# Context and k0 ahead of mask and dense weight in a fused decoder layer

**Profile.** How to read it: one execution, slowest core, us unless ns; L and a number is a source line. 1 busy time by engine, 2 the same in 40 slices (tenths; PEclk the granted TensorE clock), 3 DMA queues, 4 the chain that set the end, 5 groups by cost and what they waited for, 6 DMA issues and landing times.

```text
span 110.4 us, 2061 instructions; the slowest of 8 cores (106.7 to 110.4 us)
## 1 busy us (share of the span) xinstructions
PE 103.2 (94%) x520; PEld 77.2 (70%) x520; DVE 84.9 (77%) x160; ACT 58.4 (53%) x135; POOL 25.7 (23%) x25
## 2 busy tenths in 40 slices
PE   4969999999999999999999999899999999998880
PEld 4967794445454888856787878688887878687850
DVE  1323970665977999999999999999989997976541
ACT  4020200022017949994997999496598995721200
POOL 0100000020444004842880107002960202000100
PEclk9998559999999999999999999999999999999997
DMA  2978999999999999999999999999300000000002
GB/s 62 201 192 324 324 323 321 312 355 361 335 329 353 350 288 319 306 315 341 344 341 362 335 319 346 316 347 312 130 7 6 0 0 0 0 0 0 12 0 95
DMA packets 8229, 24.80 MB, mean 225 GB/s; under 512 B 917, under 2 KB 1557, under 8 KB 8218
## 3 DMA queue, kind: packets, MB, share of 16 engines
q1 hardware_dynamic: 8074, 24.53, 68.3%
q10 hardware_dynamic: 144, 0.13, 0.4%
HBM read 24.40 MB, written 0.26 MB: 223 GB/s over the span
## 4 chain that ended last, share of the span: by engine, by line
PE 74%; DMA 7%; issue 6%; DVE 5%; ACT 3%; SPq 1%; DVEq 0%; ACTq 0%
PE proj L419 16%; DMA w_mask_sb<-w_mask 7%; PE wo_ps L424 6%; PE proj L424 5%; PE score_ps L489 5%; PE proj L428 5%; PE proj L425 5%; PE wo_ps L425 5%; PE wo_ps L428 5%; PE turn_ps L410 4%; PE score_ps L383 3%; PE o_ps L365 3%; PE o_ps L524 2%; PE prob_ps L509 2%; DVE block_sum L698 1%
## 5 line engine op out<-in xcount | busy, mean ns | idle before, releaser
L666 DVE TENSOR_TENSOR w_lo<-raw,w_hi 128x1024 fp32r<-128x1024 f32 x30 | 38.2, 1294 | 1.4 <-ACT w_hi L569 1.3
L569 ACT ACTIVATE w_hi<-raw 128x1024 fp32r<-128x1024 f32 x30 | 30.5, 1052 | 0.0
L898 POOL TENSOR_TENSOR rot<-by_cos,by_sin 128x512 f32<-128x512 f32 x10 | 18.0, 1796 | 27.5 <-DVE by_sin L786 27.5
L424 PE MATMUL wo_ps<-w_hi,oT_hi 128*128 128x512 f32 (+1 forms) x32 | 13.1, 410 | 0.4 <-DVE oT_lo L666 0.4
L365 PE MATMUL o_ps<-idle 128*128 128x128 f32 x52 | 11.2, 399 | 1.5 <-DVE idle L825 1.5
L569 ACT ACTIVATE xT<-turn_ps 128x512 f32<-128x512 f32 (+1 forms) x3 | 1.6, 526 | 20.6 <-PE turn_ps L410 16.2
L620 ACT ACTIVATE probs<-capped,minus_max 128x64 f32<-128x64 f32 x32 | 10.7, 338 | 3.0 <-DVE row_inv L809 2.4
L428 PE MATMUL wo_ps<-w_lo,oT_hi 128*128 128x512 f32 (+1 forms) x32 | 12.1, 379 | 0.0
L425 PE MATMUL wo_ps<-w_hi,oT_lo 128*128 128x512 f32 (+1 forms) x32 | 12.1, 379 | 0.0
L365 PEld LDWEIGHTS o_ps<-idle 128*128 128x128 f32 x52 | 10.3, 301 | 2.2 <-issue 2.2
L419 PE MATMUL proj<-raw,ctxT_sb 128*128 128x512 f32 x24 | 11.1, 592 | 0.0
(11 more groups left out here) (131 smaller groups left out, 168.4 us busy)
## 6 DMA issues: line engine op xcount, KB each, us to landing
raw<-wq SPq DMA_DIRECT2D x16, 512.0 KB, 18.3
raw<-wo SPq DMA_DIRECT2D x16, 512.0 KB, 18.7
raw<-wk SPq DMA_DIRECT2D x4, 512.0 KB, 15.2
raw<-wv SPq DMA_DIRECT2D x4, 512.0 KB, 18.1
w_mask_sb<-w_mask SPq DMA_DIRECT2D x4, 256.0 KB, 8.0
w_attn_sb<-w_attn SPq DMA_DIRECT2D x4, 256.0 KB, 8.8
x_sb<-x SPq DMA_DIRECT2D x1, 256.0 KB, 2.5
ctxT_sb<-ctxT SPq DMA_DIRECT2D x1, 256.0 KB, 5.1
```

Source lines behind the costliest of these rows:

```text
L424: pe.matmul(bank, hi(c), w_hi[:, m, c, cols], start=first and c == 0, stop=False)
L569: return act.activation(dst, src, ACT.Copy)
L666: return tt(dst, value, hi.bitcast(F32), ALU.subtract)
L898: pool.tensor_tensor(rot[:, n % 2, :, :], by_cos[:, u % 2, :, :], by_sin[:, u % 2, :, :], ALU.add).then_inc(rope_added, 1)
```

**Starting point.**

| | before |
|---|---|
| time, median of 3 runs | 111.8 us (111.09 to 112.16) |
| the profiled execution | 112.02 us, span of its slowest core (core 0) 110.4 us |
| spans of the 8 cores | 106.7 to 110.4 us |
| busy on core 0: TensorE (PE), VectorE (DVE), ScalarE (ACT), GpSimd (POOL) | 103.2, 84.9, 58.4, 25.7 us |
| core 0 from 20.0 to 101.4 us: PE busy, DVE busy | 80.6 of 81.4 us, 73.1 of 81.4 us |
| DMA, core 0 | 24.80 MB; by slices of 2.76 us: 62, 201, 192, 324, 324, 323, 321, 312, ... GB/s, ending at 78 us |
| first mask tile read by VectorE, cores 4 and 0 | 8.9 and 10.5 us |

**Task.**

```python
# L0_attn: a linear layer whose 32x32 blocks are kept where the mask block has a nonzero sum
bm = mask.reshape(Nb, 32, Kb, 32).sum(axis=(1, 3)) > 0
w = (weight.reshape(Nb, 32, Kb, 32) * bm[:, None, :, None]).reshape(N, K)
x = x + einsum('bsk,nk->bsn', layernorm(x), w) + bias
# L0_xattn: 32 query heads, 8 key/value heads of 128; keys and values come from the context
q, k, v = layernorm(x) @ Wq, ctx @ Wk, ctx @ Wv
q, k = (t * cos[pos] + rotate_half(t) * sin[pos] for t in (q, k))
scores = where(mask == 0, -1e9, q @ k.T / sqrt(128))
x = x + (softmax(scores) @ v) @ Wo
# L0_ffn: 4 experts of rank 16, the best 2 per token, gates by softmax over the two
logits = flat @ Wr.T
topk_vals, topk_idx = jax.lax.top_k(logits, 2)
gates = softmax(sparse)
x = x + sum_e gates_e * (flat @ A_e.T) @ B_e * 4
```

**Change tried.**

- k0 is loaded ahead of bias and masks; the step k0 stands ahead of the fills, v0 ahead of the second turn of x; four groups of warm steps between are gone.
- q1 and k1 are split into rounded halves; values and probabilities stay whole, and the attended product is one float32 product for three rounded ones.
- The rotary table is fetched by an indirect DMA from the positions, for four one-hot products; a rotation reads its swapped half in one instruction.
- The experts' router differences are formed ahead, and their product gives all 16 logit differences.
- KEEP_WARM goes from (3, 1) to (1, 1).

Cut to its core:

```diff
 C_IDENT = 0
 C_BLOCKS = C_IDENT + P
-C_IOTA = C_BLOCKS + P
-C_TRIL = C_IOTA + POS_CH
-C_ROPE = C_TRIL + EXPERTS * EXPERTS
-C_ALL = C_ROPE + POS_CH * HEAD_DIM
-
-
-KEEP_WARM = (3, 1)
+C_AHEAD = C_BLOCKS + P
+C_ALL = C_AHEAD + EXPERTS * EXPERTS
+
+
+NO_LESS = 2.0e-38
+
...
-TILES = [tile(t) for t in "k0 q0 q1 v0 q2 q3 q4 o0 k1 v1 q5 o1 q6 o2 o3 q7 o4 o5 o6 o7".split()]
-SPLIT = [t for t in TILES if "%s%d" % t in "q2 q3 q4 o0 v1 q5 o1 q6 o2 o3 q7 o4 o5 o6 o7".split()]
-
-PROJ = [tile(t) for t in "k0 q0 q1 v0 q2 q3 q4 k1 v1 q5 q6 q7".split()]
+TILES = [tile(t) for t in "k0 v0 q0 q1 q2 k1 q3 q4 v1 o0 q5 o1 q6 o2 q7 o3 o4 o5 o6 o7".split()]
+SPLIT = [t for t in TILES if "%s%d" % t in "q1 q2 k1 q3 q4 v1 o0 q5 o1 q6 o2 q7 o3 o4 o5 o6 o7".split()]
+
+PROJ = [tile(t) for t in "k0 v0 q0 q1 q2 k1 q3 q4 v1 q5 q6 q7".split()]
 ROPE = [t for t in PROJ if t[0] != "v"]
 TURNED = ROPE
 VALUES = [t for t in PROJ if t[0] == "v"]
@@ -86,45 +85,43 @@
 HI_SLOTS = 4
 
 LOADS = """
-    x ctx con mask0 bias mask1 mask2 mask3 attn0 attn1 attn2 attn3 k0 pos rope q0 smask ar q1 v0 q2 q3
-    q4 o0 k1 v1 q5 o1 q6 o2 o3 q7 o4 o5 o6 o7 bT
+    x ctx con k0 bias mask0 mask1 mask2 mask3 attn0 attn1 attn2 attn3 v0 q0 smask ar q1 q2 k1 q3 q4 v1
+    o0 q5 o1 q6 o2 q7 o3 o4 o5 o6 bT o7
 """
 
 
 PE_ORDER = """
-    warm:14 bias:0 warm:5 turn:x0 fill:0 warm:4 fill:1 warm:3 dense:0 dense:1 dense:2 dense:3 half:k0.0
-    half:k0.1 turn:x1 table:0 half:q0.0 half:q0.1 half:q1.0 half:q1.1 turn:k0 half:v0.0 turn:q0 half:v0.1
-    scores:0 half:q2.0 half:q2.1 turn:q1 half:q3.0 half:q3.1 scores:1 half:q4.0 turn:q2 turn_a:0 half:q4.1
-    half:k1.0 turn:q3 scores:2 turn_probs:0 half:k1.1 attend:0 turn_probs:1 scores:3 half:v1.0 turn:q4 half:v1.1
-    half:o0.0 attend:1 turn_probs:2 half:o0.1 turn:k1 half:q5.0 half:q5.1 attend:2 turn_probs:3 half:o1.0
-    scores:4 half:o1.1 half:q6.0 turn:q5 half:o2.0 half:q6.1 scores:5 attend:3 half:q7.0 half:q7.1 turn:q6
-    half:o2.1 turn_probs:4 scores:6 half:o3.0 turn:q7 turn_probs:5 attend:4 half:o3.1 scores:7 turn_probs:6
-    attend:5 half:o4.0 half:o4.1 attend:6 half:o5.0 turn_probs:7 half:o5.1 attend:7 half:o6.0 half:o6.1
-    half:o7.0 half:o7.1
+    warm:14 bias:0 warm:5 turn:x0 half:k0.0 half:k0.1 fill:0 fill:1 dense:0 dense:1 dense:2 dense:3 half:v0.0
+    half:v0.1 turn:x1 half:q0.0 half:q0.1 half:q1.0 half:q1.1 turn_a:0 turn:k0 half:q2.0 turn:q0 half:q2.1
+    half:k1.0 half:k1.1 turn:q1 scores:0 half:q3.0 scores:1 turn:q2 half:q3.1 half:q4.0 turn:k1 half:q4.1
+    scores:2 turn_probs:0 half:v1.0 turn:q3 attend:0 half:v1.1 scores:3 half:o0.0 turn_probs:1 turn:q4 half:q5.0
+    attend:1 half:o0.1 scores:4 half:q5.1 half:q6.0 turn_probs:2 half:o1.0 half:q6.1 attend:2 turn_probs:3
+    half:q7.0 turn:q5 half:o1.1 scores:5 half:q7.1 half:o2.0 attend:3 turn:q6 half:o2.1 turn_probs:4 scores:6
+    half:o3.0 attend:4 turn:q7 half:o3.1 scores:7 turn_probs:5 half:o4.0 attend:5 turn_probs:6 half:o4.1
+    half:o5.0 attend:6 turn_probs:7 half:o5.1 attend:7 half:o6.0 half:o6.1 half:o7.0 half:o7.1
 """
 ACT_ORDER = """
-    context_hi:0 copy:x0 copy:x1 copy_hi:0 cosines:0 copy:k0 hi:q2.0 copy:q0 hi:q2.1 values_hi:v0 hi:q3.0
-    hi:q3.1 copy:q1 hi:q4.0 exp:0 hi:q4.1 hi:o0.1 hi:o0.0 copy_a:0 copy:q2 exp:1 hi:v1.0 copy_probs:0 copy:q3
...
+    context_hi:0 copy:x0 values:v0 copy_hi:0 copy:x1 hi:q1.0 hi:q1.1 hi:q2.0 hi:q2.1 copy:k0 hi:k1.0 hi:k1.1
+    hi:q3.0 copy:q0 hi:q3.1 hi:q4.0 copy_a:0 copy:q1 hi:q4.1 hi:v1.0 copy:q2 exp:0 exp:1 hi:v1.1 copy:k1 hi:o0.0
...
 DVE_ORDER = """
-    stats:0 context_lo:0 apply:0 blocks:0 blocks:1 blocks:2 blocks:3 masked:0 masked:1 masked:2 masked:3
-    add_x1:0 stats:1 positions:0 apply:1 onehots:0 sines:0 rope:k0 scale:0 rows_lo:0 rope:q0 center_a:0 rope:q1
-    lo:q2.0 prepare_cap:0 lo:q2.1 cap:0 values_lo:v0 lo:q3.0 lo:q3.1 max:0 rope:q2 lo:q4.0 rope:q3 lo:q4.1 cap:1
-    max:1 lo:o0.0 sum:0 rope:q4 lo:o0.1 cap:2 sum:1 max:2 probs_lo:0 lo:v1.0 rope:k1 lo:v1.1 probs_lo:1 cap:3
-    sum:2 attended_lo:0 max:3 lo:q5.0 lo:o1.0 values_lo:v1 lo:o1.1 lo:q5.1 sum:3 probs_lo:2 attended_lo:1
-    lo:q6.1 rope:q5 lo:q6.0 lo:o2.0 cap:4 max:4 attended_lo:2 lo:o2.1 lo:o3.0 lo:q7.0 probs_lo:3 rope:q6 lo:q7.1
-    cap:5 max:5 sum:4 lo:o4.1 rope:q7 attended_lo:3 sum:5 cap:6 probs_lo:4 max:6 lo:o3.1 lo:o4.0 sum:6
-    probs_lo:5 attended_lo:4 lo:o5.0 cap:7 max:7 attended_lo:5 probs_lo:6 lo:o5.1 sum:7 lo:o6.0 attended_lo:6
-    probs_lo:7 lo:o6.1 lo:o7.0 attended_lo:7 lo:o7.1
+    stats:0 blocks:0 blocks:1 apply:0 positions:0 blocks:2 blocks:3 masked:0 masked:1 context_lo:0 masked:2
+    masked:3 rope:k0 add_x1:0 stats:1 apply:1 prepare_cap:0 scale:0 center_a:0 rows_lo:0 lo:q1.0 lo:q1.1 rope:q0
+    lo:q2.0 rope:q1 lo:q2.1 lo:k1.0 lo:k1.1 rope:q2 lo:q3.0 lo:q3.1 cap:0 rope:k1 lo:q4.0 max:0 cap:1 max:1
+    lo:q4.1 lo:v1.0 sum:0 rope:q3 rope:q4 lo:v1.1 lo:o0.0 cap:2 sum:1 attended_lo:0 max:2 cap:3 lo:q5.0 max:3
+    lo:o0.1 lo:q5.1 lo:q6.0 sum:2 lo:o1.0 lo:o1.1 cap:4 attended_lo:1 lo:q6.1 sum:3 rope:q5 lo:q7.0 max:4
+    rope:q6 lo:q7.1 lo:o2.0 attended_lo:2 cap:5 sum:4 lo:o2.1 max:5 rope:q7 lo:o3.0 attended_lo:3 lo:o3.1 cap:6
+    sum:5 lo:o4.0 max:6 attended_lo:4 lo:o6.0 lo:o4.1 sum:6 cap:7 max:7 lo:o5.0 attended_lo:5 lo:o5.1 sum:7
+    attended_lo:6 lo:o6.1 lo:o7.0 attended_lo:7 lo:o7.1
 """
 POOL_ORDER = """
-    rstd:0 rstd:1 add:k0 add:q0 add:q1 add:q2 add:q3 normalise:0 normalise:1 add:q4 add:k1 normalise:2
-    normalise:3 add:q5 add:q6 normalise:4 add:q7 normalise:5 normalise:6 normalise:7
+    rstd:0 gather:0 add:k0 rstd:1 add:q0 add:q1 add:q2 add:k1 normalise:0 add:q3 add:q4 normalise:1 normalise:2
+    normalise:3 add:q5 add:q6 normalise:4 apart:0 add:q7 normalise:5 normalise:6 normalise:7
 """
...
+def rotary_factors():
+
     exponent = np.arange(0, HEAD_DIM, 2, dtype=np.float32) / np.float32(HEAD_DIM)
     inv_freq = (np.float32(1.0) / np.power(np.float32(THETA), exponent)).astype(np.float32)
     angle = np.arange(MAX_POS, dtype=np.float32)[:, None] * inv_freq[None, :]
-    table = np.concatenate([np.cos(angle), np.sin(angle)], axis=1).astype(np.float32)
-    c[:, C_ROPE:C_ALL] = table.reshape(POS_CH, P, HEAD_DIM).transpose(1, 0, 2).reshape(P, -1)
-    return c
+    cos, sin = np.cos(angle), np.sin(angle)
+    return np.concatenate([cos, cos, -sin, sin], axis=1).astype(np.float32)
 
...
-            def table(_):
-                pe.wait_ge(d_rope, 16)
-                pe.wait_ge(hot_done, POS_CH)
-                pe.wait_ge(w_masked, CH)
-                for c in range(POS_CH):
-                    mm = pe.matmul(wo_ps[:, 0:HEAD_DIM], onehot[:, c, :], con[:, C_ROPE + c * HEAD_DIM:C_ROPE + (c + 1) * HEAD_DIM],
-                                   start=c == 0, stop=c == POS_CH - 1)
-                mm.then_inc(table_filled, 1)
...
             def attend(g):
-                pe.wait_ge(p_lo_done, g + 1)
-                pe.wait_ge(v_lo_done, nth(DVE_ORDER, "values_lo", ("v", g // (KV_HEADS // KV_HALVES))))
+                pe.wait_ge(p_copied, g + 1)
+                pe.wait_ge(v_copied, nth(ACT_ORDER, "values", ("v", g // (KV_HEADS // KV_HALVES))))
                 if g:
                     pe.wait_ge(o_copied, g)
                     if ("o", g - 1) in SPLIT:
@@ -519,18 +502,15 @@
                 half_v, col = divmod(g * HEAD_DIM, BANK)
                 for b in range(CORE_BATCHES):
                     rows = slice(b * SEQ, (b + 1) * SEQ)
-                    dst = o_ps[:, b, 0:SC_W]
-                    hi, lo = (a[rows, half_v, col:col + HEAD_DIM] for a in (v_hi, v_lo))
-                    pe.matmul(dst, hi, pT_hi[rows, g % 2, :], start=True, stop=False)
-                    pe.matmul(dst, hi, pT_lo[rows, g % 2, :], start=False, stop=False)
-                    mm = pe.matmul(dst, lo, pT_hi[rows, g % 2, :], start=False, stop=True)
+                    mm = pe.matmul(o_ps[:, b, 0:SC_W], v[rows, half_v, col:col + HEAD_DIM], pT[rows, g % 2, :],
+                                   start=True, stop=True)
                 mm.then_inc(attended, 1)
...
+            pe.wait_ge(set_apart, 1)
             for c in range(CH):
                 if c % 2 == 0:
                     pe.wait_ge(x2_copied, c // 2 + 1)
-                mm = pe.matmul(score_ps[:, 0:EXPERTS], xT[:, c, :], arT[:, c, ER:], start=c == 0, stop=c == CH - 1)
+                mm = pe.matmul(score_ps[:, 0:EXPERTS * EXPERTS], xT[:, c, :], apart[:, c, :], start=c == 0, stop=c == CH - 1)
...
-            def cosines(_):
-                act.wait_ge(sin_done, 2)
-                for h in range(2):
-                    plain_copy(cos[:, h * HALF_DIM:(h + 1) * HALF_DIM], wo_ps[:, 0:HALF_DIM]).then_inc(cos_done, 1)
...
+            act.dma_start(pos_i[:, :], pos_in).then_inc(d_pos, 16)
...
             def scale(_):
                 dve.wait_ge(ln_rstd, 2)
-                dve.wait_ge(sin_done, 2)
-                dve.wait_ge(cos_done, 2)
-                dve.tensor_scalar(q_cos[:, :], cos[:, :], rstd[:, :], None, ALU.mult).then_inc(scaled, 1)
```

(111 more changed lines are left out.)

59 lines of the change are left out of this document (18 added, 41 removed).

**Estimate beforehand.** TensorE was taken as the bound from the second layer norm on. q0's start at 29.0, 72.8 behind it and a tail of 8.4 gave 110.2; half clock made 111.6, and 1.6 above the span 113.2 us, range 110.0 to 115.2.

**After the run.** New time over old: 1.071, so slower.

The change makes the kernel slower. The time is 1.071 times that of the kernel before, 95% interval 1.061 to 1.081: 119.4 and 120.0 us against 111.8. (The median of all four executions is 122.3 us; in two of them one die ran at a lower clock throughout, and the ratio leaves them out.) The profiled execution took 119.97 us, with spans of 113.5 to 118.4 us; the slowest is core 7.

What follows compares the result with a forecast made beforehand.

Steps and rivals of the forecast that it cites:

- Slower, and by way of the start: Whole kernel: q0 starts at about 29.0 us, 3.8 us later; chance 0.52 for slower by over 1%.
- k0 ahead of the dense product: Start: k0 runs from 16 to 19.4 us, so the dense product runs 20.6 to 24.0 instead of 16.0 to 20.0.
- rotation of k0 ahead of the sum: Start: the rotation of k0 stands ahead of the sum with x and adds 1.4 us before q0.
- the faster case: Start: clock stays up, transfers ahead of masks cost under 3.1 us, dense product ends 2 us earlier than thought; 110.0 us.
- The masks land 3.1 us later: Start: k0's 1 MB is transferred before the masks at 324 GB/s, so they land 3.1 us later.
- Half clock costs 1.4 us: Start: after TensorE idles some 4 us, turn x0 and k0 run partly at 1.2 GHz, about 1.4 us more on most cores.
- Taking v0 out of the part behind q0 saves 3.4 us: Behind q0: v0 moves ahead of q0, 4 x 0.86 = 3.4 us less work afterwards.
- k1 and q1 rounded save 1.1 us: Behind q0: rounded halves take 2.9 us for each of k1 and q1 instead of 3.4, 1.1 us less together.
- The attended products cost 1.1 us more: Behind q0: four unrounded passes for three, estimated 0.14 us more in each of eight groups, 1.1 us.
- The tail is 0.6 us shorter: End: the shorter expert ranking brings the gate product about 0.6 us forward, a tail of 8.4 instead of 9.0 us.

**Why the prediction was wrong.**

**The main cause of the measured outcome.** The product of q0, from which TensorE works almost without a gap, starts 9.3 us later at the median of the cores (31.9 us against 22.6) and 8.25 us later on the slowest. With the order of transfers and engines at the start put back, two groups of warm steps included, the kernel took 1.022 times the time of the kernel before, instead of 1.071. Two parts make up that 4.9 per cent. The transfer of k0's 1 MB ahead of the masks is worth 1.3. The rest, 3.6, is on the engines, and what TensorE's lower clock costs is about as large: with nothing but 25 warm steps added and the bias transferred first, the changed kernel fell from 1.071 to 1.037. The two overlap and are not to be added.

**Slower, and by way of the start: right.** I forecast 113.2 us with a range of 110.0 to 115.2; it took 119.4 to 120.0. The mechanisms named for the start (masks later, k0 ahead of the dense product, rotation of k0 ahead of the sum, idle TensorE and half clock) are all in the trace, and the rotation took the 1.4 us forecast. Against the forecast's span of 111.6 us the slowest core has 118.4. Of these 6.8 us, 3.0 lie ahead of q0 (33.4 instead of 30.4, half clock counted in both), 3.5 between q0 and the last sum (76.3 instead of 72.8), 0.3 in the tail. The low end of the range was added up slightly wrong: the faster case gives 109.8 us, not 110.0.

**The masks land 3.1 us later.** Too small. The first mask was read 4.4 us later on the slowest core, and 4.7 at the median (12.9 against 8.2). The 1 MB is 1.05 million bytes, 3.2 us at the 324 GB/s used. The transfer order alone accounts for 2.3 us at the median: 12.3 against 10.0 us in two kernels that differ in nothing else. The other 1.8 us (10.0 against 8.2) stay with k0, bias and masks transferred in their old order. These kernels fetch the positions early, which I had not counted; adding this transfer to the kernel before held x back on four of eight cores, to 6.7 to 8.4 us, and in its trace the median first mask is read at 9.9 us, at a price in time that could not be told from zero. Taking it out of the start of the changed kernel left that kernel's time as it was, 119.0 to 120.3 us.

**Half clock costs 1.4 us.** This step failed: with the clock kept up the time was 3.5 us shorter. I had counted half clock for the turn of x and a part of k0, which took 3.8 to 6.2 us instead of 3.6. I had not seen that the changed order makes two gaps close together in front of q0: TensorE waits 0.6 us for the normalised rows and 1.4 us for their copy, and on four of eight cores q0 then ran at half clock, 5.4 us instead of 3.7. With k0 and v0 both behind the dense product the first of these gaps is gone, the second is still 1.5 us, and no core ran q0 at half clock. Nor had I counted the two groups of warm steps that the change drops ahead of the dense product. The Trainium skill says in "TensorE: Matmul & The Clock Gate", "What's actually happening", that the throttled state is the default and activity releases it; the trace agrees, with 0.50 and 0.51 in the stretches after the 3.6 us wait for the bias and 1.00 where warm steps filled it.

**Taking v0 out of the part behind q0 saves 3.4 us.** This held: putting v0 back behind q1 lengthened the time from q0 to the last sum by 3.4 us at the median, from 76.1 to 79.5.

**k1 and q1 rounded save 1.1 us.** This step failed too, with its sign: they cost about 1.0 us. With both whole (unrounded), the time from q0 to the last sum is 73.5 us instead of 74.6 where the clock is up. Four remainders (what the rounding of a weight half leaves over, written by VectorE) fall away, VectorE is then busy for 21.8 instead of 24.4 us between 40 and 65 us, and TensorE's waits for it fall from three of 1.95 us together to one of 0.36. The kernel was 1.8 per cent faster; the 1.0 us is about half of that, and the rest lies ahead of q0, where the edit explains nothing. I had called TensorE the bound without adding up VectorE, which was busy 73.1 of 81.4 us already.

**The attended products cost 1.1 us more.** About 0.6: 0.64 instead of 0.56 us in each of eight groups. These three terms close the sum where the clock is up: 76.2 us, less 3.4 for v0, and 1.0 and 0.6 more, is 74.4, measured 74.6. On the slowest core half clock at q0 adds 1.7.

**The tail is 0.6 us shorter.** It was 0.3 us shorter, 8.7 instead of 9.0.

**What stays open.** With start and v0 put back and k1 and q1 whole, the kernel is still at 1.019, about 2.1 us. The attended products explain 0.6 of it. A wait of 0.7 to 2.5 us on seven cores, for a rotation that VectorE now does behind a remainder whose weights have not landed, is in the trace and not in that of the kernel before; no run tests it. The early positions' transfer may be part of the rest, but its price was not settled.

**What to carry to other kernels.**

In this kernel, moving a large product ahead of the chain that does not need it would have been free only if its data did not travel ahead of the chain's data and if the engine stayed busy until it started; ask for both in a start, where a delay goes almost straight to the end. When an order is changed, count the new gaps of TensorE, since each may cost twice: once as idle time and once as half clock in what follows, and warm steps on idle data bought 3.4 per cent here. Work moved between engines has to be judged on the engine that gets it: VectorE at 90% of a stretch had no room for four more remainders.

**What the runs showed of the hardware that was not expected.**

- A transfer of 128 rows of 4 bytes, issued on a second queue at the same moment as one of 256 KB, held that one back on four of eight cores: it was read at 6.7 to 8.4 us there and at 4.1 to 4.3 us on the others. The Trainium skill says in "DMA: Bandwidth & Descriptors", "Queues, rings and completion order", that each DMA engine takes turns between the queues it has work for; no run here shows whether that is the reason.
- Three rounded passes for each of the two attended products of a group took 0.56 us, four unrounded ones 0.64 us: 0.08 us more, far less than a third.
- TensorE was idle for 0.6 us, worked for 0.6 us and was idle for 1.4 us ahead of q0 on all eight cores; the granted clock then fell on four of them and not on the others, and q0 took 5.37 us or 3.67 us in the same program. A single wait of 1.49 us in the same place, with the start put back, was followed by 3.67 us on all eight.
